# Attention's loop over keys and values: VectorE's work on two tiles at a time

## The edit

Sums, roots, tails, reciprocals and scalings of the 64 tiles are each done for two tiles in one instruction (31 twos, then the last two tiles alone). There are four buffers of squares instead of two, six slots of keys and values instead of four, and the gram comes six tiles behind instead of four. The bias products of tiles n and n + 1 are issued together ahead of the products of tile n. ScalarE's squares and copies stay one tile each. To make room, the squares and reciprocals move to another tile that is free by then, sums and deviations into the weights of the sweeps.

```diff
     KV_COLS = PARTS * KVN
     GROUPS = 2 * PARTS * 2 * HEADS
     KV_TILES = B * CHUNKS
-    KV_BANKS, KV_SLOTS = 3, 4
-    GRAM_LAG, SCALE_LAG = 4, 2
+    KV_BANKS, KV_SLOTS, SUM_SLOTS = 3, 6, 4
+    GRAM_LAG = 6
+    TWOS = [(n, 2) for n in range(0, KV_TILES - 2, 2)] + [(KV_TILES - 2, 1), (KV_TILES - 1, 1)]
     N_PIX = H * W
 
     sweeps = []
...
         hid = gram_kv.rearrange("p k u v h e -> p (k u v h e)")[:, 0:B * NT].rearrange("p (b n) -> p b n", b=B)
         hid_wide = hid.rearrange("p b n -> p (b n)").rearrange("p (u n) -> p u n", u=2)
         squares_wide = stripe_a[:].rearrange("p (u n) -> p u n", u=2)
-        sq = in_ring(2 * 2 * KV_COLS).rearrange("p (k n) -> p k n", k=2)
-        ssum = in_ring(KV_SLOTS * GROUPS).rearrange("p (k n) -> p k n", k=KV_SLOTS)
-        sdev = in_ring(KV_SLOTS * GROUPS).rearrange("p (k n) -> p k n", k=KV_SLOTS)
-        dprod = in_ring(KV_SLOTS * GROUPS // 2).rearrange("p (k n) -> p k n", k=KV_SLOTS)
-        rkv = in_ring(KV_SLOTS * GROUPS // 2).rearrange("p (k n) -> p k n", k=KV_SLOTS)
-
-        gram_one = sq[:, 0, 0:4 * P].rearrange("p (b n) -> p b n", b=B)
+        spent_taps = w_taps[:].rearrange("p k s n -> p (k s n)")
+
+        def by_tiles(flat, at, n):
+            return flat[:, at:at + SUM_SLOTS * n].rearrange("p (k n) -> p k n", k=SUM_SLOTS)
+
+        sq = [flat[:, 0:2 * 2 * KV_COLS].rearrange("p (k n) -> p k n", k=2) for flat in (stripe_a[:], in_ring(2 * NT * 2))]
+        rkv = by_tiles(stripe_a[:], 2 * 2 * KV_COLS, GROUPS // 2)
+        ssum = by_tiles(spent_taps, 0, GROUPS)
+        sdev = by_tiles(spent_taps, SUM_SLOTS * GROUPS, GROUPS)
+        dprod = by_tiles(spent_taps, 2 * SUM_SLOTS * GROUPS, GROUPS // 2)
+
+        def two_of(n):
+            return next(i for i, (first, count) in enumerate(TWOS) if first <= n < first + count)
+
+        def in_slots(ap, two, slots):
+            first, count = TWOS[two]
+            return ap[:, first % slots:first % slots + count]
+
+        gram_one = sq[0][:, 0, 0:4 * P].rearrange("p (b n) -> p b n", b=B)
         gram_sb = sb("gram_sb", [P, B, C])
-        r_sb = sq[:, 1, 0:2 * (P + 1)].rearrange("p (b n) -> p b n", b=2)
+        r_sb = sq[0][:, 1, 0:2 * (P + 1)].rearrange("p (b n) -> p b n", b=2)
 
         late_kvb = sb("late_kvb", [C, B * KVN])
         plain, prefix = (stripe_b[:, k * 6 * P // 2:(k + 1) * 6 * P // 2].rearrange("p (m g e) -> p m g e", m=3, e=HD) for k in range(2))
...
                     last = nc.gpsimd.tensor_copy(kvb_all[:, b, :].rearrange("p (g e) -> p g e", e=HU), helmert[0:C, 2, :, 0:HU])
                 last.then_inc(basis_ready, 1)
 
-            def tails(n):
-
-                slot_ = n % KV_SLOTS
-                pool.wait_ge(deviation_ready, n + 1)
-                if n >= KV_SLOTS:
-                    pool.wait_ge(gram_done, n - KV_SLOTS + 1)
-                tail = gram_kv[:, slot_, :, :, :, HU]
-                nc.gpsimd.tensor_scalar(tail, sdev[:, slot_, :].rearrange("p (u v h) -> p u v h", v=2, h=HEADS),
+            def tails(two):
+
+                first, count = TWOS[two]
+                pool.wait_ge(deviation_ready, two + 1)
+                if first >= KV_SLOTS:
+                    pool.wait_ge(gram_done, first + count - KV_SLOTS)
+                tail = in_slots(gram_kv, two, KV_SLOTS)[:, :, :, :, :, HU].rearrange("p k u v h -> p (k u) v h")
+                nc.gpsimd.tensor_scalar(tail, in_slots(sdev, two, SUM_SLOTS).rearrange("p k (u v h) -> p (k u) v h", v=2, h=HEADS),
                                         EPS, None, ALU.add).then_inc(tails_ready, 1)
-                pool.wait_ge(tails_ready, n + 1)
-                nc.gpsimd.tensor_tensor(dprod[:, slot_, :].rearrange("p (u h) -> p u h", h=HEADS),
+                pool.wait_ge(tails_ready, two + 1)
+                nc.gpsimd.tensor_tensor(in_slots(dprod, two, SUM_SLOTS).rearrange("p k (u h) -> p (k u) h", h=HEADS),
                                         tail[:, :, 0, :], tail[:, :, 1, :], ALU.mult).then_inc(scale_product_ready, 1)
 
             def scale_wide():
...
             scale_first_row(1)
             add_residual(1)
 
-            for n in range(KV_TILES):
-                tails(n)
+            for two in range(len(TWOS)):
+                tails(two)
 
             scale_x()
 
...
 
             def kv_square(n):
                 act.wait_ge(kv_done, n + 1)
-                if n >= 2:
-                    act.wait_ge(group_sums_ready, n - 1)
-                nc.scalar.activation(sq[:, n % 2, :].rearrange("p (q n) -> p q n", q=2), kv_banks(n), ACT.Square).then_inc(kv_squared, 1)
-
-            def kv_root(n):
-                act.wait_ge(group_sums_ready, n + 1)
-                if n >= KV_SLOTS:
-                    act.wait_ge(tails_ready, n - KV_SLOTS + 1)
-                nc.scalar.activation(sdev[:, n % KV_SLOTS, :], ssum[:, n % KV_SLOTS, :], ACT.Sqrt, scale=1.0 / HU).then_inc(deviation_ready, 1)
+                if n >= 4:
+                    act.wait_ge(group_sums_ready, two_of(n - 4) + 1)
+                nc.scalar.activation(sq[n // 2 % 2][:, n % 2, :].rearrange("p (q n) -> p q n", q=2), kv_banks(n), ACT.Square).then_inc(kv_squared, 1)
+
+            def kv_root(two):
+                first, count = TWOS[two]
+                act.wait_ge(group_sums_ready, two + 1)
+                if first >= SUM_SLOTS:
+                    act.wait_ge(tails_ready, two_of(first + count - 1 - SUM_SLOTS) + 1)
+                nc.scalar.activation(in_slots(sdev, two, SUM_SLOTS), in_slots(ssum, two, SUM_SLOTS), ACT.Sqrt,
+                                     scale=1.0 / HU).then_inc(deviation_ready, 1)
 
             def kv_copy(n):
                 if n >= KV_SLOTS:
...
 
             for n in range(KV_TILES):
                 kv_square(n)
-                if n:
-                    kv_root(n - 1)
                 kv_copy(n)
-            kv_root(KV_TILES - 1)
+                if n and n == TWOS[two_of(n)][0]:
+                    kv_root(two_of(n) - 1)
+            kv_root(len(TWOS) - 1)
             act.wait_ge(gram_done, KV_TILES)
             nc.scalar.activation(gram_one.rearrange("p b n -> p (b n)")[:, 0:B * C], bank[6][:, 0:B * C], ACT.Copy).then_inc(gram_copied, 1)
             nc.scalar.activation(gelu_seen[:], eps_t[:], ACT.Gelu)
...
             nc.tensor.matmul(bank[7][0:C, 0:B], wq_t[:], gn_c[0:C, :], start=True, stop=True).then_inc(small_product_done, 1)
             keep_warm(WARM_ENDS)
 
-            def kv_products(n):
-
-                b, j = n % B, n // B
+            def kv_bias(n):
+
+                b = n % B
+                if n < 2:
+                    pe.wait_ge(bias_ready, n + 1)
                 if n >= KV_BANKS:
                     pe.wait_ge(kv_copied, n - KV_BANKS + 1)
                 for q in range(2):
                     blk = slice(q * C, (q + 1) * C)
                     nc.tensor.matmul(pair[n % KV_BANKS][:, q * BANK:q * BANK + KV_COLS].rearrange("p (t n) -> p t n", t=PARTS),
                                      picks[blk, :], bias_rows[blk, b, :].unsqueeze(1).to_broadcast([C, PARTS, KVN]), start=True, stop=False)
+
+            def kv_products(n):
+
+                b, j = n % B, n // B
                 for t in range(PARTS):
                     top, w = t % 2 * P, j * (PARTS // 2) + t // 2
                     for q in range(2):
...
             def gram(n):
 
                 b, slot_ = n % B, n % KV_SLOTS
-                pe.wait_ge(v_scaled, n + 1)
+                pe.wait_ge(v_scaled, two_of(n) + 1)
                 for t in range(PARTS):
                     for q in range(2):
                         for r in range(2):
...
 
             for n in range(KV_TILES):
                 if n < 2:
-                    pe.wait_ge(bias_ready, n + 1)
+                    kv_bias(n)
+                elif n % 2 == 0:
+                    kv_bias(n)
+                    kv_bias(n + 1)
                 if n == KV_BANKS - 1:
                     operands()
                     nc.tensor.matmul(bank[6][:, 0:C], uv[:, 0, :], wq[:], start=True, stop=True)
...
             nc.vector.tensor_scalar(v_o1[:], bank[6][:, C:2 * C].unsqueeze(1).to_broadcast([P, 2, C]), 1.0 / N_PIX, None, ALU.mult)
             link(nc.vector.tensor_copy(q_ext[:, :, P], bank[6][:, 2 * C:2 * C + B]))
 
-            def kv_sum(n):
-                dve.wait_ge(kv_squared, n + 1)
-                if n >= KV_SLOTS:
-                    dve.wait_ge(deviation_ready, n - KV_SLOTS + 1)
-                nc.vector.tensor_reduce(ssum[:, n % KV_SLOTS, :], sq[:, n % 2, :].rearrange("p (g e) -> p g e", e=HU),
+            def kv_sum(two):
+                first, count = TWOS[two]
+                dve.wait_ge(kv_squared, first + count)
+                if first >= SUM_SLOTS:
+                    dve.wait_ge(deviation_ready, two_of(first + count - 1 - SUM_SLOTS) + 1)
+                nc.vector.tensor_reduce(in_slots(ssum, two, SUM_SLOTS).rearrange("p k g -> p (k g)"),
```

(31 more changed lines are left out.)

## The computation

```python
qkv = (xf @ qkv_w.T + qkv_b).reshape(B, N, 8, 24)      # N = 16384 pixels, 8 heads
q, k, v = split(qkv)                                   # 8 channels each
k = kln_w * (k - mean(k)) / (std(k, ddof=1) + 1e-5) + kln_b
v = vln_w * (v - mean(v)) / (std(v, ddof=1) + 1e-5) + vln_b
kv = einsum('bhnd,bhne->bhde', k, v) / N               # the "gram"
ret = q @ kv + x
out = gelu(ret @ o1_w.T + o1_b) @ o2_w.T + o2_b + x
```

## The kernel as it stood

| what | value |
|---|---|
| time, median of 3 runs | 2589.78 us |
| profiled execution | 2589.27 us, span 2587.4 us |
| granted TensorE clock, mean | 0.991 |
| PE busy | 2495.7 us (96%) |
| PEld busy | 2393.6 us (93%) |
| VectorE busy | 1801.5 us (70%) |
| ScalarE busy | 1228.4 us (47%) |
| GpSimd busy | 348.4 us (13%) |

### One profiled run, no edit

How to read it: one execution, slowest core, us unless ns; L and a number is a source line. 1 busy time by engine, 2 the same in 40 slices (tenths; PEclk the granted TensorE clock), 3 DMA queues, 4 the chain that set the end, 5 groups by cost and what they waited for, 6 DMA issues and landing times. The chain is left out here.

```text
span 2587.4 us, 116220 instructions
## 1 busy us (share of the span) xinstructions
PE 2495.7 (96%) x46044; PEld 2393.6 (93%) x46044; DVE 1801.5 (70%) x5718; ACT 1228.4 (47%) x2642; POOL 348.4 (13%) x523
## 2 busy tenths in 40 slices
PE   1899999999999999999899999999999999998999
PEld 1299999999999999999899999999999999997883
DVE  7966666666666666677666666666666666777996
ACT  0766663222233333377666642222333333676887
POOL 1520000000000000066100000000000000644545
PEclk9999999999999999999999999999999999998999
DMA  7810001222450000087700012222700000440006
GB/s 272 216 50 0 0 0 43 60 60 61 94 48 0 0 5 0 0 260 163 199 1 0 0 29 61 61 61 75 80 0 0 0 0 0 114 114 2 4 4 260
DMA packets 324014, 155.11 MB, mean 60 GB/s; under 512 B 155473, under 2 KB 319826, under 8 KB 319826
## 3 DMA queue, kind: packets, MB, share of 16 engines
q1 hardware_dynamic: 321600, 153.41, 23.0%
q10 hardware_dynamic: 2322, 0.53, 0.1%
HBM read 70.00 MB, written 50.33 MB: 47 GB/s over the span
## 5 line engine op out<-in xcount | busy, mean ns | idle before, releaser
L947 PE MATMUL banks<-x_row,w_taps 128*64 128x124 f32 (+2 forms) x40640 | 2200.5, 270 | 5.9 <-DVE x_row L1198 3.9
L947 PEld LDWEIGHTS banks<-x_row,w_taps 128*64 128x64 f32 x40640 | 2198.6, 135 | 7.9 <-issue 5.0
L1207 DVE SCALAR_TENSOR_TENSOR x_row<-banks,sweep_nbias,biased_row 128x128 f32<-128x128 f32 x2032 | 713.0, 351 | 716.6 <-PE banks L947 691.9
L696 ACT ACTIVATE biased_row<-state,sweep_bias 128x256 f32 (+1 forms) x762 | 512.7, 673 | 1041.2 <-DVE state L1210 606.9
L692 ACT ACTIVATE biased_row<-state,aff,gn_a 128x64 f32 (+1 forms) x1016 | 364.5, 429 | 183.9 <-DVE state L1216 181.0
L1210 DVE SCALAR_TENSOR_TENSOR state<-banks,sweep_nbias,biased_row 128x128 f32 (+1 forms) x1016 | 443.3, 436 | 0.0
L580 POOL TENSOR_TENSOR state<-state,stripe_a 128x256 f32<-128x256 f32 x96 | 66.9, 737 | 1982.6 <-DVE state L1210 1968.6
L1216 DVE SCALAR_TENSOR_TENSOR state<-banks,sweep_nbias,biased_row 128x64 f32 (+1 forms) x1016 | 236.8, 274 | 0.1
L1216 DVE SCALAR_TENSOR_TENSOR turn_ring<-banks,sweep_nbias,biased_row 128x64 f32<-128x64 f32 x1016 | 236.7, 274 | 0.0
L999 PEld LDWEIGHTS banks<-stripe_b,state 64*64 64x64 f32 x2048 | 81.8, 245 | 14.1 <-issue 14.1
L999 PE MATMUL banks<-stripe_b,state 64*64 64x112 f32 x2048 | 93.3, 320 | 0.0
(11 more groups left out here) (149 smaller groups left out, 927.2 us busy)
## 6 DMA issues: line engine op xcount, KB each, us to landing
state<-turn_ring SPq DMA_DIRECT2D x512, 64.0 KB, 1.9
resid<-state SPq DMA_DIRECT2D x94, 256.0 KB, 3.9
state<-x_in SPq DMA_DIRECT2D x16, 1024.0 KB, 20.6
stripe_a<-resid SPq DMA_DIRECT2D x32, 512.0 KB, 5.3
stripe_b<-resid SPq DMA_DIRECT2D x32, 512.0 KB, 5.4
out_y<-state SPq DMA_DIRECT2D x16, 1024.0 KB, 4.1
res<-resid SPq DMA_DIRECT2D x32, 256.0 KB, 7.3
resid<-state SPq DMA_DIRECT2D x16, 512.0 KB, 6.5
```

Of the source, the lines that this page charges most:

```text
L696: nc.scalar.activation(as_cells(n, biased_row[:, k, :, :]), cells(n, slice(0, B), i, k, g), ACT.Identity, bias=sweep_bias[:, n:n + 1]).the ...
L947: last = nc.tensor.matmul(out_ps[blk, :, lo:hi], w_taps[:, n % 2, s, blk], x_row[c][src][:, :, s + lo:s + hi], start=at == 0, stop=at == T ...
L1207: nc.vector.scalar_tensor_tensor(x_row[c][par][:, :, 2:2 + HALF], ps, nb, br, ALU.max, ALU.add).then_inc(row_ready[c], 1)
```

## Expected

TensorE was taken to bound the attention loop. Terms of -2 to -3.5 us in the loop and +2 to +2.5 us at its end made about -1 us: 2588.8 us, range 2584.5 to 2592.5 us.

## On the chip

The edit hardly moved the run time (-0.38%).

The changed kernel takes 2578.51 us, the median of 6 runs (2577.81 to 2580.18), against 2588.58 us before (6 runs): a ratio of 0.9962, with a 95% interval of 0.9952 to 0.9972. It is 10 us faster, outside the forecast range.

What follows compares the result with a forecast made beforehand.

Steps and rivals of the forecast that it cites:

- TensorE sets the pace, and VectorE's saving only gives slack: Attention loop: TensorE takes 2.23 us a tile and hardly waits; VectorE, just as full at 2327 ns, follows it.
- Of the 0.22 us gap behind the bias: TensorE, bias to main products: fewer shape switches save 0.05 to 0.1 us a pair, 1.5 to 3 us over 31 pairs.
- VectorE saves about 0.1 us a tile: VectorE in the loop: fixed shares of sum and scaling saved once per two tiles, some 0.1 us each; reciprocal next to nothing.
- The longer lag: Start of the loop: two gram products leave the fill, saving another 0.5 us or so.
- The end of the loop: After the last product: late double scaling of tiles 60 and 61 precedes tile 63's sum, costing 2 to 2.5 us.

## Afterwards

### Why the prediction was wrong

The forecast was a gain of about 1 us; the kernel became 10 us faster. The main cause: the attention's loop had two limits close to each other, TensorE with 4.49 us for two tiles and VectorE with 4.46 us (4.37 us in an early stretch). The change lowers both, TensorE's to 4.13 us by issuing the bias products of two tiles together, which is worth some 10 us over the loop, and VectorE's far enough not to stand in the way. Either half alone gives nothing: the bias products in twos alone measured 2589.73 us, VectorE's work in twos with the bias one tile at a time 2589.78 us, against 2588.39 us before. With the bias in twos and VectorE merely given a shorter sum (three of seven squares left out) the kernel took 2578.73 us, the time of the changed kernel (2578.51 us) within its uncertainty.

Point by point:

- *TensorE sets the pace, and VectorE's saving only gives slack.* Right for the kernel before. With VectorE in twos and TensorE as before, VectorE was idle 0.34 us for every two tiles and the pace stayed at 4.48 us. Right for the kernel after too: leaving out three of the seven squares of VectorE's sum changed neither the pace (4.12 us) nor the time (2578.93 us). But it missed that this slack is what the other half of the change must have: with VectorE one tile at a time, a faster TensorE ran into VectorE's limit after two twos, first of 4.37 us and then of 4.46 us.
- *Of the 0.22 us gap behind the bias 0.05 to 0.1 us for two tiles would go, 1.5 to 3 us in all.* This is the step that failed, a term of the sum that was mis-sized by a factor of about five. Two tiles save 0.36 us, some 11 us over 31 twos. The reasoning was that four bias products must stream as long as two times two. By their starts they do not: two more cost 0.20 us (0.60 us from the first bias load to the next products, against 0.40 us for two). The other 0.16 us lay where the prediction did not look, ahead of the bias: the bias follows the gram's loads by 0.70 us, a product of the gram's own 64 x 64 shape by 0.54 us. So the cost of going over to the bias products and back stands on both sides of them, and only one side shows as idle time; on the other the loads just start later. That this is the switch of shape itself is likely but not shown: the bias products also have another type (fp32r instead of fp32) and more columns (448 instead of 112 or 64), and no run changed one of these alone. The Trainium skill says in "TensorEngine Tiling (Array Packing)", Key Properties, that changing the tiling mode drains TensorE. It gives no price; the later starts on both sides agree with it, 0.36 us for each two switches (there and back) that fall away.
- *VectorE saves about 0.1 us a tile, next to nothing of it on the reciprocal.* Too small: 0.40 us for two tiles, 0.145 of it on the reciprocal (2 x 543 against 941 ns). It did not move the sum, but with only 0.2 us saved for two tiles VectorE would, by an estimate from its 4.46 us, have stayed at 4.26 us and become the limit, above TensorE's 4.13 us.
- *The longer lag gives about 0.5 us in the fill.* Too small: with the bias one tile at a time and the rest of the change in place it gave 2.0 us. About 0.9 us of that is two grams that come behind the last product instead, and about as much is a shorter wait ahead of the first gram (0.52 us against 1.45 us), which the prediction did not count.
- *The end of the loop grows by 2 to 2.5 us.* Right in kind and nearly in size: it grew by 2.9 us, from 6.9 to 9.8 us, and as forecast the double scaling stands ahead of the last tile's sum. In the kernel that has VectorE's twos alone it grew by 2.8 us and ate the 2.0 us of the fill.

In sum, the loop's main part lost 12.5 us (2.0 from the longer lag, if it gives as much here as with the bias one tile at a time, and the other 10.5 from the pace), its end took back 2.9 us, and the parts ahead of and behind it were 0.9 us shorter, which is within the scatter of the traces: 10.5 us of span.

### What to carry to other kernels

Where two engines are both full in a loop, read the pace of each from its own starts; if they lie within a few per cent, a change to one of them alone can measure as worthless, as both did here, and both must be lowered together before either pays. Count what a switch of TensorE's tile shape costs on both sides: compare the distance of load starts across a switch with the distance between the same kinds of work without one, and do not go by the idle time that the profile shows. Longer units of work lengthen the end of a loop, which runs on behind its last product; here that took back 2.9 of the 12.5 us that the loop's main part had gained.

### What the runs showed of the hardware

- Two products of 64 x 128 weights and 448 columns between work in 64 x 64 weights cost 0.40 us from their load to the next products' load, four cost 0.60 us. Behind 32 loads of 64 x 64 weights such a load started 0.70 us after their first, a load of 64 x 64 weights 0.54 us after it. Shape, type (fp32r against fp32) and columns were not told apart.
- VectorE's reciprocal took 543 ns for 64 elements a partition and 941 ns for 128: by a straight line through these two, an estimate, about 6.2 ns an element and 145 ns that do not depend on the length.
- The scaling over two tiles took 1301 ns on average in the changed kernel, but 1227 ns with the bias one tile at a time, where VectorE had idle time. Idle time is not the whole matter: the scaling of one tile took 693 ns in the kernel before, where VectorE had next to none, and 769 ns with the bias in twos and the shorter sum, where it had some. What makes the difference was not tried.
